# New instruction orders for a gated delta-rule attention and FP4 feed-forward kernel on one core, four steps moved to VectorE, and the inverse's products written contiguously

## Chip, cores and metric

The kernel runs on one core of a Trainium2 chip. The metric is the device time of one execution in microseconds, as the median over runs.

## What is computed

One pre-norm layer: x + attention(layernorm(x)), then x + ffn(layernorm(x)). There are 8 sequences of 1024 tokens with 256 features, all in float32.

```python
# attention: 16 heads of 16; q and k normalised to length 1
alpha = sigmoid(x @ Wg.T + bg); beta = sigmoid(x @ Wb.T + bb)
Sk = einsum('bhij,bhj->bhi', S, k_t)
S = a * (S - b * Sk[..., :, None] * k_t[..., None, :]) + b * v_t[..., :, None] * k_t[..., None, :]
o = einsum('bhij,bhj->bhi', S, q_t)          # one step; 1024 steps in sequence
# ffn: inputs and weights rounded to FP4 with one scale per 16 values
gate = fp4_linear(x, w_gate); y = fp4_linear(x, w_up)      # 256 -> 704
h = silu(gate) * y
return fp4_linear(h, w_down)                               # 704 -> 256
```

## The kernel before

The 1024 steps are cut into 64 chunks of 16 tokens. A chunk holds 16 tokens of 8 sequences, so it fills the 128 partitions. Within a chunk the recurrence is written as a triangular system: a table of decayed products of keys (`gram`, turned through DRAM into `lane` and then `ta`), its inverse in place in `ta`, a solve with the inverse on TensorE (`solve`), and an update of the state `S`.

A chunk m passes these stages, each a small function on one engine:

- **Input.** SP loads `xa`; ACT and POOL work out the layer norm (`spread_a`, `rstd_of_a`, `normal_a`); PE turns it (`turn_xn_a`) and projects it (`project_qk`, `project_vg`). POOL refines the key and query norms (`newton_steps`, eleven small instructions), finishes the gates (`gates`) and packs the scales (`pack_scales`). DVE turns the pack into lanes (`to_lanes`); half of the lanes is taken on ACT (`lanes_even`), half on DVE (`lanes_odd`); ACT makes `decay`, DVE scans it (`decay_scan`).
- **Inverse.** DVE scales the table (`decayed_gram`, `scaled_gram`) and inverts it in blocks of 2, then 4 (`fours_a` to `fours_d`), 8 (`eights_a` to `eights_d`) and 16 (`whole_a` to `whole_d`). A doubling is two products (`right`, `left`; lines 360 and 366) of w*w*w elements into `prod`, each followed by a sum. Of these the two small `left` products (`eights_c`) run on POOL. SP stores the result (`store_ta`) and loads it back in eight pieces (`load_tpa`).
- **State.** PE reads the state (`read_low`, `read_high`), ACT copies it, PE turns it (`turn_rd`), DVE scales it (`read_scaled`) and adds v (`residual`, which writes `R`). PE solves (`solve_low`, `solve_high`), ACT keeps `W` (`keep_w`), PE updates (`update_low`, `update_high`) and attends. POOL makes the keys with their decays (`key_ends`, which writes `kt`) and the decayed state (`state_decayed`); SP spreads `kt` into `ktz` in eight pieces (`place_keys`); DVE writes the new state (`state`).
- **Output and ffn.** `outputs`, `turn_o`, `attention_out`, `keep_x2`, a second layer norm (`spread_c`, `rstd_of_c`, `normal_c`), FP4 rounding (`x_max` to `x_out`), `gate_up_0` to `gate_up_2`, `silu`, `hidden`, FP4 rounding (`h_max` to `h_out`), `down_low` and `down_high`, `keep_out`, `store_out`.

Each engine has a `head` that is written out by hand for the first chunks, and a `turn(n)` that runs for n from 4 to 67, in which each stage is called for its own chunk (n + 3 down to n - 4). The order of the calls in `turn` is the order on that engine; engines meet only through semaphores, and an engine does nothing past a wait that is not met. `at_an_end(m)` marks the first and last 8 chunks, where waits that another wait implies are kept; in the middle they are left out.

In a turn of before, POOL calls `eights_c(n+1)`, then `newton_steps(n+2)` and `gates(n+2)`. DVE waits for those at `v_beta(n+1)` and `to_lanes(n+1)`, for ACT at `lanes_odd(n+1)`, and for `xn_c` at `x_max(n-2)`. SP calls `load_xa`, `place_keys(n-1)`, `store_gram(n+1)`, `store_ta(n)`, `load_xc`, `load_lane(n+1)`, `load_tpa(n)`, `store_out(n-4)`.

The product as it is written before (lines 354 to 367):

```python
def products(m, w):
    return prod[:, m * w ** 3:(m + 1) * w ** 3].rearrange("p (i k j) -> p i j k", i=w, k=w)
def right(eng, m, w):
    o = 2 * w * m
    return eng.tensor_tensor(products(m, w), cells(o, o + w, (ROW, w), (1, w), (0, w)),
                             cells(o + w, o + w, (0, w), (ROW, w), (1, w)), ALU.mult)
```

The innermost index of the output is k, whose step in `prod` is w elements; both inputs are read at a step of 0 or 1.

## Time and profile before

| | us |
|---|---|
| median of 3 runs | 1602.86 |
| lowest and highest | 1597.59, 1607.73 |
| the profiled execution | 1601.0 |
| its span | 1599.3 |

The span is what the profile covers; 1.7 us of the execution lie around it. The profile's mean granted clock of TensorE is 0.969 of full speed. Times in rows are microseconds from the span's start, unless a column says ns. The 64 turns of the kernel lie one behind another, and a turn takes some 23 us; a stretch of two turns shows nearly all that there is to see of the middle.

### The profile page before, as it was taken

Reading aid. Unit: us, or ns where it says so; the run is one execution under the profiler, and the core shown is the slowest. Engines: PE = TensorE matmul, PEld = TensorE weight load, DVE = VectorE, ACT = ScalarE, POOL = GpSimd, SP = SyncE. Lnnn points to the kernel's source line nnn. Section 1 sums busy time; section 2 is a strip of 40 time slices with the busy share of each in tenths; the row PEclk is TensorE's granted clock in tenths of the full one; section 3 lists DMA queues with packets and bytes.
Section 4 is the critical chain, followed back from the end, with each engine's and each line's share of the span. In section 5 each row is a group of like instructions: output and inputs, shape, how many; then the busy total and the mean of one; then the engine's idle time right before and its main releaser. Section 6 shows DMA issues by size and latency. Waiting matters only on the chain.

```text
span 1599.3 us, 98992 instructions
## 1 busy us (share of the span) xinstructions
PE 1476.1 (92%) x44706; PEld 991.6 (62%) x44706; DVE 1273.3 (80%) x3360; ACT 774.3 (48%) x2323; POOL 690.1 (43%) x1804
## 2 busy tenths in 40 slices
PE   5669999999999999999999999999999999999886
PEld 3446666666666666666666666666666666666553
DVE  5677888878888888887888888888888878888753
ACT  4344454554554455545545554554555455544321
POOL 4452544444454445435444543444454445434300
PEclk8769999999999999999999999999999999999897
DMA  3323334433333433333333334333333333333310
GB/s 110 74 38 68 77 60 79 76 69 67 74 80 59 78 75 77 60 77 77 67 70 75 79 58 79 75 78 58 74 80 72 66 74 78 59 74 75 61 22 10
DMA packets 467718, 110.34 MB, mean 69 GB/s; under 512 B 415968, under 2 KB 450400, under 8 KB 467296
## 3 DMA queue, kind: packets, MB, share of 16 engines
q1 hardware_dynamic: 467296, 104.01, 33.1%
q8 instruction: 350, 5.73, 1.5%
q14 instruction: 72, 0.59, 0.1%
HBM read 53.59 MB, written 41.94 MB: 60 GB/s over the span
## 4 chain that ended last, share of the span: by engine, by line
PE 36%; DVE 31%; POOL 7%; SPq 7%; issue 7%; DMA 6%; ACT 5%; ACTq 0%; DVEq 0%; POOLq 0%
PE ps_f L1036 13%; SPq L409 6%; PE ps_c L1000 4%; PE ps_f L1043 4%; PE ps_qk L1010 3%; PE ps_tr L1206 3%; DVE qh_r L1377 2%; DMA ktz<-kt 2%; DVE qh_amax L1359 2%; POOL prod L366 2%; DVE S L1569 2%; DVE qh_r L1372 2%; DVE ta L1586 2%; DVE prod L360 2%; PE ps_qk L1018 2%
## 5 line engine op out<-in xcount | busy, mean ns | idle before, releaser
L1036 PE MATMUL ps_f<-wguT,xqT 128*128 128x512 f32 (+1 forms) x768 | 360.3, 594 | 4.7 <-ACT xqT L804 1.1
L366 POOL TENSOR_TENSOR prod<-ta,mid 128x64 f32<-128x64 f32 x128 | 74.6, 607 | 477.5 <-DVE mid L1401 477.5
L1043 PE MATMUL ps_f<-wdT,hqT 128*128 128x256 f32 (+1 forms) x768 | 214.8, 408 | 7.9 <-DVE hid L1544 6.3
L1036 PEld LDWEIGHTS ps_f<-wguT,xqT 128*128 128x128 f32 x768 | 133.8, 193 | 98.2 <-issue 69.6
L804 ACT COPY xqT<-ps_c 128x256 f32<-128x256 f32 x64 | 23.9, 373 | 299.1 <-PE ps_c L974 299.1
L1043 PEld LDWEIGHTS ps_f<-wdT,hqT 128*128 128x128 f32 (+1 forms) x768 | 131.1, 190 | 47.2 <-issue 23.6
L1010 PEld LDWEIGHTS ps_qk<-W,ktz 128*32 128x32 f32 x8192 | 85.8, 112 | 109.4 <-issue 67.4
L1206 PE MATMUL ps_tr<-wprojT,oxT 128*128 128x512 f32 x256 | 135.0, 652 | 0.5 <-ACT oxT L787 0.5
L563 POOL TENSOR_TENSOR rn<-newton,rn 128x32 f32<-128x32 f32 x128 | 127.4, 996 | 10.6
L1000 PEld LDWEIGHTS ps_c<-R,tpa 32*32 32x32 f32 x8192 | 84.9, 107 | 73.2 <-issue 67.7
L1028 PEld LDWEIGHTS ps_qk<-KQ,KP 32*32 32x32 f32 x8192 | 84.7, 106 | 67.6 <-issue 59.3
L1000 PEld LDWEIGHTS ps_c<-W,tpa 32*32 32x32 f32 x8192 | 84.1, 106 | 59.7 <-issue 58.0
L1000 PE MATMUL ps_c<-R,tpa 32*32 32x16 f32 x8192 | 97.3, 181 | 24.3 <-DVE R L1700 14.2
L645 ACT ACTIVATE qh_m<-qh_r 128x704 f32<-128x704 f32 x64 | 50.6, 791 | 129.3 <-DVE qh_r L1372 129.3
L1010 PE MATMUL ps_qk<-W,ktz 128*32 128x32 f32 x8192 | 100.6, 201 | 12.8 <-DMA ktz<-kt 7.7
L1000 PE MATMUL ps_c<-W,tpa 32*32 32x16 f32 x8192 | 99.1, 181 | 13.4 <-issue 11.5
L1028 PE MATMUL ps_qk<-KQ,KP 32*32 32x32 f32 x8192 | 99.3, 195 | 11.3 <-ACT KQ L800 6.4
L1018 PE MATMUL ps_qk<-KQ,S 32*32 32x32 f32 x8192 | 99.3, 195 | 7.6 <-issue 4.3
L1018 PEld LDWEIGHTS ps_qk<-KQ,S 32*32 32x32 f32 x8192 | 84.3, 106 | 31.8 <-issue 26.5
L1359 DVE TENSOR_REDUCE qx_amax<-xn_c 128x16 f32<-128x256 f32 x64 | 26.9, 420 | 94.6 <-ACT xn_c L738 94.6
L360 DVE TENSOR_TENSOR prod<-ta 128x64 f32<-128x64 f32 (+1 forms) x192 | 95.6, 541 | 0.1
L530 POOL TENSOR_TENSOR gcm<-lane_mask,gam 128x16 f32<-128x16 f32 x64 | 13.8, 216 | 189.3 <-DVE gam L1533 189.3
(178 smaller groups left out, 3416.4 us busy)
## 6 DMA issues: line engine op xcount, KB each, us to landing
gram_dram<-gram SPq DMA_DIRECT2D x64, 256.0 KB, 3.5
lane<-gram_dram SPq DMA_DIRECT2D x64, 256.0 KB, 3.6
ta_dram<-ta SPq DMA_DIRECT2D x64, 256.0 KB, 4.6
tpa<-ta_dram SPq DMA_DIRECT2D x512, 32.0 KB, 2.7
xa<-in_x SPq DMA_DIRECT2D x64, 128.0 KB
xc<-in_x SPq DMA_DIRECT2D x64, 128.0 KB, 4.3
ktz<-kt SPq DMA_DIRECT2D x512, 16.0 KB
out_dram<-outb SPq DMA_DIRECT2D x64, 128.0 KB
```

The costliest lines, as they stand in the source:

```text
L360: return eng.tensor_tensor(products(m, w), cells(o, o + w, (ROW, w), (1, w), (0, w)), cells(o + w, o + w, (0, w), (ROW, w), (1, w)), ALU.mult)
L366: return eng.tensor_tensor(products(m, w), cells(o, o, (ROW, w), (1, w), (0, w)), y.unsqueeze(1).broadcast_to([P, w, w, w]), ALU.mult)
L409: sp.dma_start(ktz[p, b], kt[p]).then_inc(kt_placed, 16)
L563: own.step(nc.gpsimd.tensor_tensor(rn[:], newton[:], rn[:], ALU.mult))
L1000: last = nc.tensor.matmul(bank[quad(r), h * DH:(h + 1) * DH], tpa[quad(r), m & 1, h, which].rearrange("p o t -> p (o t)"), rows[quad(r), h ...
L1010: last = nc.tensor.matmul(ps_qk[quad(q), g:g + 2 * DH], ktz[:, b, cols], W[:, cols], start=True, stop=True)
L1018: last = nc.tensor.matmul(spread[quad(q), a, :, b], S[quad(q), a * B + b].rearrange("p o i -> p (o i)"), KQ[quad(q), m & 1, :, a, b * STEP ...
L1028: last = nc.tensor.matmul(ps_qk[quad(q), g:g + 2 * STEPS], KP[quad(q), a, b].rearrange("p o s -> p (o s)"), KQ[quad(q), m & 1, :, a, b * S ...
L1036: last = nc.tensor.matmul(FFN_BANKS[i][:, 0:hi - lo], xqT[:, c, :], wguT[:, c, lo:hi], start=(c == 0), stop=(c == KC - 1))
L1043: last = nc.tensor.matmul(ps_f0[:, 0:D], hqT[0:w, c, :], wdT[0:w, c, :], start=(c == 0), stop=(c == FC - 1))
L1206: last = nc.tensor.matmul(ps_tr[:], oxT[:, 1, c, :], wprojT[:, c, 0:2 * D], start=(c == 0), stop=(c == KC - 1))
L1359: return nc.vector.tensor_reduce(q["amax"][:, 0:n // FP4_BLOCK], blocks(src), AX_X, ALU.max, apply_absolute_value=True)
```

## The change

1. **Steps moved between engines.** `eights_c`, `key_ends` and `state_decayed` go from POOL to DVE, `lanes_even` from ACT to DVE. POOL keeps the layer norms' scales, `newton_steps`, `gates`, `pack_scales` and `chunk_decays`.
2. **The products.** `eights_a`, `eights_c`, `whole_a` and `whole_c` use new forms, `right_by_k` and `left_by_k`. They write `prod` from its first element to its last, and one of the two inputs is read at a step of 16 elements (`right_by_k`) or w elements (`left_by_k`).
3. **New orders** in `turn` on all five engines, and a new `head` on each. PE's turn begins at `gram_low(n+1)`, which before stood near its end, so the chunks that meet in it are the same ones; between the two halves of `solve`, `attend`, `update` and `read` stand other pieces. SP's `place_keys` is called for chunk n, before for n-1, and stands behind `load_tpa(n)`; `load_xa` is called for n+4; `load_lane` follows `store_gram` at once.
4. **PSUM banks.** The gram, the solve, the attend and the spread decays now share `ps_tr`; update, read and their transposes `ps_c0`; the projection of q and k `ps_qk`; v, g and b `ps_c1`; turned keys and the attention's output `ps_vg`. Waits follow the new neighbours: `solve_low` waits for `gram_ready` too, `key_ends` (now on DVE) waits for `kt_placed`, `place_keys` for `updated`.
5. In the head, the weights' FP4 rounding is spread anew between the steps of chunks 0 to 4, and SP loads the projection's weights ahead of the gate and up weights.

The same matmuls, copies and transfers are issued, in the same sizes.

```diff
+        def right_by_k(eng, m, w):
+            o = 2 * w * m
+            return eng.tensor_tensor(prod[:, m * w ** 3:(m + 1) * w ** 3].rearrange("p (i k j) -> p i k j", i=w, k=w),
+                                     cells(o, o + w, (ROW, w), (0, w), (1, w)),
+                                     cells(o + w, o + w, (0, w), (1, w), (ROW, w)), ALU.mult)
+        def left_by_k(eng, m, w):
+            o = 2 * w * m
+            y = mid[:, m * w * w:(m + 1) * w * w].rearrange("p (j k) -> p k j", k=w)
+            return eng.tensor_tensor(prod[:, m * w ** 3:(m + 1) * w ** 3].rearrange("p (i k j) -> p i k j", i=w, k=w),
+                                     cells(o, o, (ROW, w), (0, w), (1, w)),
+                                     y.unsqueeze(1).broadcast_to([P, w, w, w]), ALU.mult)
...
@@ gpsimd
-            def state_decayed(m):
-            def key_ends(m):
-            def eights_c(m):
...
             def turn(n):
-                at(n - 2, rstd_of_c)
-                at(n + 1, chunk_decays)
-                at(n - 1, state_decayed)
+                at(n + 1, newton_steps)
                 at(n + 3, rstd_of_a)
-                at(n, key_ends)
-                at(n + 1, eights_c)
-                at(n + 2, newton_steps)
-                at(n + 2, gates)
-                at(n + 2, pack_scales)
+                at(n + 1, gates)
+                at(n + 1, pack_scales)
+                at(n, chunk_decays)
+                at(n - 2, rstd_of_c)
@@ vector
+            def eights_c(m):
+                dve.wait_ge(eights_2, m + 1)
+                left_by_k(nc.vector, 0, 4)
+                left_by_k(nc.vector, 1, 4).then_inc(eights_3, 1)
+            def key_ends(m):
+                dve.wait_ge(kt_placed, 16 * B * m)
+                if at_an_end(m):
+                    dve.wait_ge(tok_ready, m + 1)
...
             def whole_a(m):
                 dve.wait_ge(eights_ready, m + 1)
-                right(nc.vector, 0, 8).then_inc(whole_1, 1)
+                right_by_k(nc.vector, 0, 8).then_inc(whole_1, 1)
@@ tensor
             def solve_low(m):
                 pe.wait_ge(tpa_loaded, 16 * B * (m + 1))
+                pe.wait_ge(gram_ready, min(m + 3, NT))
                 pe.wait_ge(r_ready, m + 1)
@@ sync
             def place_keys(m):
+                sp.wait_ge(updated, m)
                 if at_an_end(m):
```

Three places of the orders, in the middle of the run. On DVE before, the end of the inverse in a turn, from the sums of the 8-blocks on (`ta` is the inverse, `prod` and `mid` its products and sums, `pack` what POOL hands over; the first row waits for POOL's product, `vb` for POOL's gates):

```order
L1407 TENSOR_REDUCE ta<-prod 128x4x4 x2
L1691 TENSOR_TENSOR rg<-ps_c,tok 128x512
L360 TENSOR_TENSOR prod<-ta 128x8x8x8
L1700 TENSOR_TENSOR R<-vb,rg 128x256
L1401 TENSOR_REDUCE mid<-prod 128x64
L1711 TENSOR_TENSOR x<-ps_f,xc 128x256
L366 TENSOR_TENSOR prod<-ta,mid 128x8x8x8
L1492 TENSOR_SCALAR tok<-backT,pm 128x48
L1496 TENSOR_TENSOR vb<-ps_vg,pack 128x256
```

And on DVE in the changed kernel, the stretch that follows `residual` in a turn (`S_old`, `kt`, the first `lanev` and the small `prod<-ta,mid` are the moved steps; `kt` waits for `kt_placed`):

```order
L373 TENSOR_TENSOR prod<-ta 128x64 x2
L1496 TENSOR_TENSOR S_old<-S,gcs 128x512
L1366 TENSOR_REDUCE mid<-prod 128x32
L1506 TENSOR_SCALAR lanev<-packT,pm 128x80
L380 TENSOR_TENSOR prod<-ta,mid 128x64 x2
L1372 TENSOR_REDUCE ta<-prod 128x4x4 x2
L1521 SCALAR_TENSOR_TENSOR lanev<-packT,pm,lanev 128x80
L1528 TENSOR_TENSOR x<-ps_vg,xc 128x256
L373 TENSOR_TENSOR prod<-ta 128x512
L1537 SCALAR_TENSOR_TENSOR gam<-decay,seed 128x272
L1544 TENSOR_TENSOR kt<-raw,tok 128x256
```

In this stretch the inverse no longer waits for POOL, and one wait on a transfer (`kt_placed`) is new on DVE. On PE before, the rows ahead of the solve (its first row, `ps_c<-R,tpa`, waits for `R` and for the inverse's pieces; `hid` waits for `hq_ready`):

```order
L1206 MATMUL ps_tr<-wprojT,oxT 128x512 x2
L1028 MATMUL ps_qk<-KQ,KP 32x32 x32
L981 MATMUL ps_f<-ident,hid 128x128 x5
L981 MATMUL ps_f<-ident,hid 64x128
L974 MATMUL ps_c<-ident,xq 128x128 x2
L1000 MATMUL ps_c<-R,tpa 32x16 x32
L1036 MATMUL ps_f<-wguT,xqT 128x384 x2
L1000 MATMUL ps_c<-R,tpa 32x16 x32
```

And on PE in the changed kernel, from the first row of a turn to the gate and up products (the solve, `ps_tr<-R,tpa`, waits for `R`, the pieces and the gram's copy):

```order
L996 MATMUL ps_tr<-KQ,KP 32x32 x32
L1065 MATMUL ps_c<-ident,rdT 128x128 x4
L1074 MATMUL ps_vg<-woutT,oxT 128x256 x2
L996 MATMUL ps_tr<-KQ,KP 32x32 x32
L949 MATMUL ps_f<-ident,hid 128x128 x5
L949 MATMUL ps_f<-ident,hid 64x128
L942 MATMUL ps_f<-ident,xq 128x128 x2
L968 MATMUL ps_tr<-R,tpa 32x16 x32
L1004 MATMUL ps_f<-wguT,xqT 128x384 x2
```

Between the turning of the reads (`rdT`) and the solve that needs what DVE makes of it stood both halves of the gram, the long projection and the transposes; now there stand attention's output, one half of the gram and the transposes, and the gram's copy too has to be done before the solve. On SP before, one turn:

```order
L438 DMA out_dram<-outb 128x256
L401 DMA xa<-in_x 128x256
L409 DMA ktz<-kt 16x256 x8
L413 DMA gram_dram<-gram 128x16x32
L418 DMA ta_dram<-ta 128x512
L423 DMA xc<-in_x 128x256
L427 DMA lane<-gram_dram 128x512
L433 DMA tpa<-ta_dram 16x32x16 x8
```

And on SP in the changed kernel:

```order
L458 DMA out_dram<-outb 128x256
L415 DMA xc<-in_x 128x256
L419 DMA gram_dram<-gram 128x16x32
L426 DMA lane<-gram_dram 128x512
L430 DMA ta_dram<-ta 128x512
L435 DMA xa<-in_x 128x256
L444 DMA tpa<-ta_dram 16x32x16 x8
L454 DMA ktz<-kt 16x256 x8
```

The keys now follow the inverse's pieces instead of preceding the gram's store, and `load_lane` stands right behind the store whose landing it waits for.

## Rows read from the trace of the kernel before

**Rows 1.** Busy time in three stretches: stretch, its length, PE, PEld, DVE, ACT, POOL, clock, DMA

```profile
0.00:133.00 133.00, 86.89 (x2468) 60.00 (x2468) 85.48 (x193) 54.50 (x154) 54.38 (x142) 0.76 0.34 77
133.00:1507.00 1374.00, 1321.23 (x41177) 890.63 (x41177) 1144.23 (x3077) 698.97 (x2113) 628.53 (x1645) 1.00 0.37 71
1507.00:1600.00 93.00, 67.96 (x1064) 40.95 (x1062) 43.61 (x92) 20.85 (x58) 7.23 (x17) 0.83 0.09 21
```

**Rows 2.** PE in order of time: start, us, what, and idle time before it

```profile
810.95 0.60 PE L1190 MATMUL ps_c<-ident,rdT 128*128 128x128 f32 x4
...
815.48 0.38 PE L974 MATMUL ps_c<-ident,xq 128*128 128x128 f32 x2
816.20 0.72 PE L1000 MATMUL ps_c<-R,tpa 32*32 32x16 f32 x64 [0.34 <-DVE R L1700]
817.03 0.91 PE L1036 MATMUL ps_f<-wguT,xqT 128*128 128x384 f32 x2
...
833.62 0.60 PE L1190 MATMUL ps_c<-ident,rdT 128*128 128x128 f32 x4
```

**Rows 3.** Waits: who waited for whom, us in total, times, longest

```profile
DVE qx_amax L1359 <- ACT xn_c L738: 94.6, 63, 6.2
...
DVE vb L1496 <- POOL pack L568: 64.8, 59, 1.1
...
PEld ps_qk L1010 <- DMA ktz<-kt: 41.7, 43, 2.0
...
DVE lanev L1514 <- ACT lanev L722: 28.8, 61, 1.4
...
PE ps_c L1000 <- DVE R L1700: 14.2, 31, 1.0
```

**Rows 4.** POOL in order of time, the same turn

```profile
812.59 1.21 POOL L366 TENSOR_TENSOR prod<-ta,mid 128x64 f32<-128x64 f32 x2 [8.40 <-DVE mid L1401]
...
818.88 0.24 POOL L568 TENSOR_SCALAR pack<-pack 128x64 f32<-128x64 f32 x1
```

**Rows 5.** DVE in order of time: that turn's two waits, and a strided reading at the start

```profile
2.26 0.36 DVE L1391 TENSOR_REDUCE head_of<-ident 128x16 f32<-128x128 f32 x1
...
819.16 0.42 DVE L1496 TENSOR_TENSOR vb<-ps_vg,pack 128x256 f32<-128x256 f32 x1 [1.11 <-POOL pack L568]
...
823.32 0.42 DVE L1359 TENSOR_REDUCE qx_amax<-xn_c 128x16 f32<-128x256 f32 x1 [1.36 <-ACT xn_c L738]
```

**Rows 6.** DVE's groups by form: shapes, count, busy us, mean ns, idle before

```profile
L360 DVE TENSOR_TENSOR prod<-ta 128x512 f32<-128x512 f32 x64 | 69.8, 1091 | 0.1
...
L1610 DVE TENSOR_TENSOR ta<-ta,lanev 128x512 f32<-128x512 f32 x64 | 43.9, 685 | 0.1
...
L1700 DVE TENSOR_TENSOR R<-vb,rg 128x256 f32<-128x256 f32 x64 | 27.3, 426 | 0.1
...
L360 DVE TENSOR_TENSOR prod<-ta 128x64 f32<-128x64 f32 x128 | 25.7, 266 | 0.0
...
L1401 DVE TENSOR_REDUCE mid<-prod 128x32 f32<-128x128 f32 x64 | 17.7, 277 | 0.1
...
L1492 DVE TENSOR_SCALAR tok<-backT,pm 128x48 f32<-128x48 f32 x64 | 15.2, 238 | 0.1
```

**Rows 7.** SP's queue in order of time: start, us of issuing, transfer

```profile
801.59 4.83 SPq L433 DMA_DIRECT2D tpa<-ta_dram  x8
...
813.22 6.13 SPq L409 DMA_DIRECT2D ktz<-kt  x8
819.46 0.52 SPq L413 DMA_DIRECT2D gram_dram<-gram  x1
820.38 0.55 SPq L418 DMA_DIRECT2D ta_dram<-ta  x1
...
822.89 0.32 SPq L427 DMA_DIRECT2D lane<-gram_dram  x1
823.92 2.52 SPq L433 DMA_DIRECT2D tpa<-ta_dram  x4
```

More of the change, by code:

```diff
@@ new lines, in attend_high, with turn_xn_a, turn_kq @@
+            def attend_high(m):
+                if at_an_end(m):
+                    pe.wait_ge(w_ready, m + 1)
+                solve(m, H8, KQ_Q, W, ps_tr).then_inc(aw_done, 1)
+            def turn_xn_a(m):
+                pe.wait_ge(raw_ready, m)
+                if at_an_end(m):
+                    pe.wait_ge(xn_a_ready, m + 1)
+                    pe.wait_ge(squared, m)
+                transposed(ps_qk[:, 0:D], xn_a).then_inc(xn_a_turned, 1)
+            def turn_kq(m):
+                if at_an_end(m):
+                    pe.wait_ge(raw_ready, m + 1)
+                for k in range(2):
+                    for a in range(HALVES):
+                        c = k * D + a * P
+                        last = nc.tensor.transpose(ps_vg[:, c:c + P], raw[:, m & 1, c:c + P], ident[:])
+                last.then_inc(kq_turned, 1)
@@ L1499, in tokens_odd @@
+                nc.vector.tensor_tensor(blocks(xq[:]), blocks(qx["r"][:, 0:D]), over(qx["scale"][:, 0:NB_X], FP4_BLOCK), ALU.mult).then_inc(xq_ready, 1)
             def tokens_odd(m):
@@ new lines, in h_max, with outputs, h_scale @@
+            def h_max(m):
+                dve.wait_ge(hid_ready, m + 1)
+                block_max(qh, hid[:], F).then_inc(h_maxed, 1)
+            def outputs(m):
+                dve.wait_ge(aw_done, m + 1)
+                if at_an_end(m):
+                    dve.wait_ge(aw_half, m + 1)
+                nc.vector.tensor_tensor(o_tok[:], rg[:, KQ_Q], ps_tr[:, 0:D], ALU.add).then_inc(o_ready, 1)
+            def h_scale(m):
+                dve.wait_ge(h_maxed, m + 1)
+                block_scale(qh, F).then_inc(h_scale_ready, 1)
@@ L1822, in head @@
+                gu_a_take()
+                decayed_gram(3)
+                gu_a_out()
+                down_w_add()
+                outputs(1)
+                scaled_gram(3)
+                to_tokens(3)
                 x_max(0)
-                gu_a_take()
-                decay_scan(3)
-                to_tokens(2)
+                tokens_even(3)
+                state(1)
                 x_scale(0)
-                whole_d(2)
-                decayed_gram(3)
-                norm_sums(4)
@@ L1932, in turn @@
+                at(n - 1, outputs)
+                at(n - 3, h_scale)
                 at(n + 2, biased)
-                at(n - 1, state)
-                at(n - 3, h_max)
-                at(n - 3, h_scale)
-                at(n + 1, decayed_gram)
                 at(n - 3, h_inverse)
                 at(n - 3, h_grid)
+                at(n - 1, state)
+                at(n + 1, decayed_gram)
+                at(n - 2, x_grid)
+                at(n + 1, scaled_gram)
+                at(n - 3, h_add)
```

1493 lines of the change are left out of this document (724 added, 769 removed).

## The prediction

> **What bounds the kernel now.** I read the busy times by stretch first [rows 1], cut where PE turns the reads of chunk 3 (133 us) and of chunk 63 (1507 us). The reader is to see that the middle is nearly everything: 1374 us for 59 turns, so 23.29 us a turn. PE is busy 96% of it, at a granted clock of 1.00 in the same row; DVE is busy 83%. The head takes 133 us with PE busy 87 and DVE 85.5; the tail 93 us with PE busy 68.
>
> So PE looks like the bound, and the next view is PE in order of time over one turn [rows 2]. The turning of the reads starts at 810.95 and again at 833.62, a turn of 22.67 us. The two transposes of `xq` start at 815.48 and the solve behind them at 816.20, 0.72 us, though two transposes add only 0.22 (four take 0.60 in the first row, two 0.38, and the ends overlap with what follows). The solve waits for `R` from DVE and is followed after 0.83 us, some 0.15 more than its 0.72 less such an overlap. That is 0.5 + 0.15 = 0.65 us of stall, so PE's own work is 22.0 us a turn. The mean turn is 1.3 us longer, 76 us in all.
>
> Why does DVE come late, if it is busy only 83%? The table of waits [rows 3] names what it waits for: `xn_c` from ACT in 63 of 64 turns (94.6 us), `pack` from POOL 59 times (64.8), the lanes from ACT 61 times (28.8). A wait that comes back in every turn is a ring. POOL's and DVE's rows of one turn [rows 4, 5] show it: DVE's sum of the 4-blocks releases POOL's product at 812.59; POOL then runs it and the Newton steps until the gates at 818.88 to 819.12; DVE, which has waited 1.11 us, goes on at 819.16 with `vb`; the lanes go through ACT (28.8 over 61 waits, 0.47 us), then the decays and the normalised input follow on ACT, and DVE waits 1.36 us more before 823.32. These three are 1.11 + 0.47 + 1.36 = 2.9 us, and a turn of 22.67 less 2.9 leaves DVE 19.7 us of work, issue gaps included; its busy time in the middle, 1144 us over 59 turns, is 19.4 [rows 1]. I take 19.6. The ring, 22.5 us, is then as long as PE's work and a little longer. Two bounds of the same length, each waiting for the other at its odd moments, give the mean of 23.29. SP adds some: the keys land just when PE wants them, 43 waits and up to 2.0 us [rows 3].
>
> **The change part by part.** PE's instructions stay the same, so its work stays 22.0 us a turn.
>
> *Moved to DVE.* The decayed state is 512 elements, as `scaled_gram` is: 0.685 us [rows 6], less some 0.08 by which neighbours overlap, 0.60. The keys are 256 elements, as `R`: 0.43 less 0.08, 0.35. The even lanes are 80 elements, between `tok` at 48 (0.24) and `R`: 0.20 net. `eights_c` is two of the small products at 0.266 [rows 6], 0.35 with the wait for the sum ahead. Sum 1.5 us a turn, so DVE's work becomes 21.1 us. Against it, POOL leaves the ring: the 1.21 us of [rows 4] and the 5 us of Newton steps behind it no longer lie between two pieces of the inverse and `vb`, since the norms' guess is now made some 12 us before `pack` is wanted. ACT leaves it at the lanes. The waits of 1.11 and 0.47 us go; that for `xn_c` (x2, then ACT's passes, POOL's scale and ACT again) I estimate at 0.1 us at most, since 4 us of DVE's work now stand between x2 and `x_max`.
>
> *The products.* The two large ones take 1.09 us each; the same 512 elements with contiguous streams take 0.685 [rows 6]. The output was written at a step of 8 elements; now it is contiguous, but one input is read at a step of 16 or 8. The trace has one reading at a step of 16: the sum over 128 elements at the start takes 0.36 us [rows 5], the same size contiguous 0.277 [rows 6]. That is 0.62 ns an element, for 512 elements 0.32 us, which would make the new form 1.0 us. Bounds: 0.685 (the whole gap is regained) and 1.15 (the reading costs as much as the writing did, and a little more for the longer step). I take 0.85, between the one row that is near and the contiguous one: two large products give back 0.5 us a turn and DVE has 20.6 us of work for PE's 22.0. This matters only through DVE's slack.
>
> On this the Trainium skill, Advanced Engine Details and Errata, section SBUF Cachelines, says that full speed needs at least two hits on one 16-byte line. Both inputs' new steps leave a line with every element, so by that rule the new form costs as much as the old, 1.09; DVE would have 21.1 us of work and the turn would come to 22.6 by the same reckoning, 1551 us in all. The row on the sum over 128 elements agrees with it in kind, not fully in size.
>
> *The hand-overs.* With both engines in order, what counts is whether each comes in time. I laid the steps of PE's turn end to end from the first half of the gram (t = 0) and followed the four hand-overs that PE needs, with the trace's mean duration for each step between; the times below are such sums. (a) The reads are turned at 1.2. DVE scales them, does the lanes' transpose, the norm sums and `R`: 3.35. The solve stands at 3.8: slack 0.4. The gram's copy starts at 2.95 and ends at 3.5: slack 0.3. (b) `W`: the second half of the solve ends at 6.6, but ACT has the decays and the second layer norm's passes ahead until 7.7; ready 8.15, wanted 8.5. (c) The third gate and up product ends at 11.1; silu until 12.0, `hidden`, `h_max`, `outputs` until 14.2; wanted at 14.3. (d) `state` until 16.5, wanted at 16.7. Before, (a) failed in about half the turns. Now all four hold, but by 0.1 to 0.4 us only. So I don't expect 22.0 on average: I put 0.4 us of stall on a turn, a third of today's 1.3. A turn of 22.4 instead of 23.29 over 59 turns is -52 us. Bounds: 22.05 (-73 us) and 23.2 (-5 us).
>
> *SP.* Issuing in a turn: pieces 4.83, keys 6.13, four others 0.3 to 0.75 each [rows 7]; with waiting out the gram's landing (819.46 to 822.89, 3.4 us) and the inverse's (820.38 to 823.92, 3.5) one behind the other I get about 20 us of 22. It fits, and the keys land 13 us after the inverse is stored and 5 us before PE's update: the 43 waits of [rows 3] go. What is queued behind `load_lane` is the store of the inverse, wanted only a turn later. The table of the next chunk lands at t = 14, wanted at 16.5.
>
> *Head.* 133 us with DVE idle 47.5 of them [rows 1]. The weights' rounding, some 16 passes of 1.5 to 1.8 us, is spread anew, and POOL's product is gone from the chain of the first inverses. How much of the idle time goes I can't work out; the first 15 us are loading, and of the rest I take a third, -10 us. Bounds -25 and +8 (DVE's added 1.5 us in each of five chunks, nothing regained).
>
> *Tail.* 93 us, a chain through the last chunk's ffn that keeps its stages and loses nothing: 0, bounds -5 and +5.
>
> Sum against the profiled execution: 1601 - 52 - 10 = 1539 us. That execution lies 1.9 us under the median of 1602.86. A change within 1% (16 us) is about what a measurement of this kernel can't tell from none.
>
> **Rivals.** *PE's floor is reached*: all four hand-overs hold everywhere, -73, and the head gives 15: 1513. For it: ACT's, DVE's and PE's durations hardly vary in the trace. Against it: margins of 0.1 us, and DMA landings that vary by microseconds.
>
> *DVE is the new bound.* If the products gain nothing and each same-engine wait adds its gap, DVE needs 21.5 us, every late hand-over is passed on in full, and the turn is 23.0: -17 us, head 0: 1584. For it: 1.5 us are added to an engine that already made PE wait in half the turns. Against: 2.9 us of idle time leave.
>
> *The slower side: the keys' ring.* `key_ends` now waits on DVE for the last `ktz` piece, and 15 us of DVE's turn are queued behind it, `x_max`, `hidden`, `state` among them; before, only POOL waited. From the inverse's end: store 3.5, `xa` 0.45, pieces 4.83, keys 6.13, landing about 2, together 17 us; then 3.5 us of DVE's work until the next inverse's end: a ring of 20.5 us. It decides from 22 us on. The issue times contain single pieces of up to 1.4 us where 0.6 is usual; if a full queue or slower landings make the ring 24 us, the middle gains 0.7 us a turn, +42, and with nothing from the head: 1643.
>
> **How the numbers follow.** Forecast (22.2 to 22.7 us a turn) 0.58, floor 0.10, DVE bound 0.20, keys' ring 0.12. The likeliest gives 1539; the range reaches from the floor to just past DVE's bound: 1510 to 1590. Faster by over 1% is a time under 1587: the forecast, the floor and a little of DVE's case, 0.72; within 1% 0.17; slower 0.11.
>
> **What would show it.** Right: PE busy in the middle up from 96% to over 98%, a turn of about 22.4 us; POOL no longer in DVE's waits, DVE's idle mostly before `hid`, for silu; large products at 0.7 to 1.0 us; hardly a wait of PE on `ktz`. Wrong: a wait of DVE's `kt` on the transfer of `ktz` in most turns (the keys' ring), large products at 1.09 and PE waiting for `R`, `W` or `o_tok` in most turns (DVE's bound), or a stretch before the third chunk's reads longer than 133 us.

## The result and the profile after

| | before | after |
|---|---|---|
| median of the runs, us | 1600.22 (4 runs) | 1548.90 (4 runs) |
| lowest and highest | 1595.39, 1607.73 | 1544.73, 1550.81 |
| span of the profiled execution | 1599.3 | 1549.1 |

The ratio is 0.9678, with a 95% interval of 0.9646 to 0.9709: 51 us faster. The prediction was 1539, range 1510 to 1590. The size is right within 10 us, but the largest term, the middle, came out 18 us smaller than forecast, and part of that was made up elsewhere.

The stretches are cut at the same two events as in [rows 1]: where PE turns the reads of chunk 3, and 59 turns later. (The prediction calls the second one chunk 63. It is chunk 62; the 59 turns are right.) Columns as in [rows 1].

```profile
0.00:123.00 123.00, 85.05 (x2539) 57.85 (x2540) 94.54 (x227) 57.95 (x162) 51.07 (x141) 0.81 0.38 84
123.00:1463.00 1340.00, 1313.28 (x41125) 877.47 (x41112) 1237.20 (x3362) 688.30 (x2039) 533.19 (x1396) 1.00 0.37 73
1463.00:1550.00 87.00, 65.00 (x1065) 40.09 (x1063) 44.20 (x93) 20.86 (x58) 4.19 (x12) 0.84 0.09 22
```

The head is 10 us shorter (133 to 123), the middle 34 (1373.6 to 1339.2 between the exact starts, so 23.28 to 22.70 us a turn), the tail 6 (92.5 to 86.7). PE is busy 98% of the middle, DVE 92%, or 21.0 us a turn where it was 19.4. The chain that ended last says the same; it was PE 36%, DVE 31%, POOL 7% before.

```profile
PE 83%; DVE 5%; issue 3%; DMA 3%; SPq 3%; POOL 2%; ACT 1%; DVEq 0%; ACTq 0%; POOLq 0%
```

PE in order of time, against [rows 2]: the solve stands right behind the two transposes, with no bracket for an idle time, and the next turn's solve starts at 922.32. This turn is 22.17 us long.

```profile
899.84 0.38 PE L942 MATMUL ps_f<-ident,xq 128*128 128x128 f32 x2
900.15 0.73 PE L968 MATMUL ps_tr<-R,tpa 32*32 32x16 f32 x64
900.80 1.56 PE L1004 MATMUL ps_f<-wguT,xqT 128*128 128x384 f32 x4
...
922.00 0.38 PE L942 MATMUL ps_f<-ident,xq 128*128 128x128 f32 x2
```

DVE's waits over the whole run, against [rows 3]: the 64.8 us for POOL's `pack` are down to 7.0 in 3 waits, the 28.8 for ACT's lanes are gone, that for `xn_c` is down from 94.6 to 32.4, and the transfer of the keys, which DVE now waits for, holds it up 5 times. The largest is now that for PE's turned reads.

```profile
DVE rg L1466 <- PE ps_c L1065: 44.7, 58, 2.1
...
DVE qx_amax L1324 <- ACT xn_c L766: 32.4, 56, 5.1
...
DVE kt L1544 <- DMA ktz<-kt: 3.3, 5, 0.9
```

The turn of DVE that answers to [rows 5] has one short wait left; `vb` starts without any:

```profile
904.05 0.42 DVE L1551 TENSOR_TENSOR vb<-ps_c,pack 128x256 f32<-128x256 f32 x1
...
906.90 0.42 DVE L1324 TENSOR_REDUCE qx_amax<-xn_c 128x16 f32<-128x256 f32 x1 [0.41 <-ACT xn_c L766]
```

POOL in order of time, against [rows 4]: the Newton steps are done long before `pack` is finished, with the layer norm's scales between.

```profile
910.94 0.22 POOL L554 TENSOR_SCALAR newton<-newton 128x32 f32<-128x32 f32 x1
...
918.81 0.35 POOL L571 TENSOR_SCALAR pack<-scaled_b 128x32 f32<-128x32 f32 x1
```

PE's waits in the middle (123 to 1463 us):

```profile
PE ps_c L978 <- issue: 9.0, 14, 1.6
PE ps_tr L968 <- issue: 5.7, 11, 0.9
PE ps_c L986 <- issue: 4.3, 10, 0.9
...
PE ps_f L942 <- DVE o_tok L1621: 1.8, 2, 1.4
...
PE ps_tr L968 <- DVE R L1486: 0.9, 1, 0.9
```

`R` held PE up 31 times over the whole run before [rows 3]. Now it is 3 times, one of them in the middle. The list counts only pauses of more than 0.15 us. The median step from the last matmul on `xq` to the first of the solve shows the same gain in every turn: 0.43 us before, 0.20 now. What is left is "issue": idle time of PE ahead of a small matmul for which the profile names no releaser, not a semaphore and not a transfer. It lies in the update (L978), the solve (L968) and the read (L986), each a run of 64 matmuls of 16 or 32 columns, mostly between two matmuls of the same run.

To see how much of it there is, I took from the trace the step from each matmul to the next, the median step of each kind of neighbours, and summed what was more than 0.15 us above it, in the middle:

| us in the middle | before | after |
|---|---|---|
| inside a run of equal matmuls | 32.3 | 30.1 |
| between two runs (a hand-over) | 27.0 | 5.7 |
| the rest, a turn | 22.28 | 22.09 |

Here "inside" and "between" are pauses that stand out against the median; a delay that comes in most turns is in "the rest". The gain of 34 us is 21 of pauses between runs, 11 in the rest (0.19 x 59), which the shorter step into the solve alone would cover (0.23 x 59 = 13), and 2 inside the runs.

DVE's groups by form, against [rows 6]:

```profile
L380 DVE TENSOR_TENSOR prod<-ta,mid 128x512 f32<-128x512 f32 x64 | 69.4, 1084 | 2.1
L373 DVE TENSOR_TENSOR prod<-ta 128x512 f32<-128x512 f32 x64 | 65.2, 1019 | 0.1
...
L1496 DVE TENSOR_TENSOR S_old<-S,gcs 128x512 f32<-128x512 f32 x64 | 43.8, 685 | 0.0
...
L1544 DVE TENSOR_TENSOR kt<-raw,tok 128x256 f32<-128x256 f32 x64 | 26.0, 407 | 3.5 <-DMA ktz<-kt 3.3
...
L1506 DVE TENSOR_SCALAR lanev<-packT,pm 128x80 f32<-128x80 f32 x64 | 18.4, 288 | 0.1
```

The `right` product went from 1091 to 1019 ns, `left` stayed at 1084. The moved steps cost what the rows of before said (685 and 407 ns; for the lanes 288).

SP in order of time, against [rows 7], and its waits over the whole run:

```profile
902.28 0.54 SPq L415 DMA_DIRECT2D xc<-in_x  x1
902.86 0.44 SPq L419 DMA_DIRECT2D gram_dram<-gram  x1
906.31 0.32 SPq L426 DMA_DIRECT2D lane<-gram_dram  x1
908.19 0.32 SPq L430 DMA_DIRECT2D ta_dram<-ta  x1
908.55 0.43 SPq L435 DMA_DIRECT2D xa<-in_x  x1
910.22 5.64 SPq L444 DMA_DIRECT2D tpa<-ta_dram  x8
915.91 5.46 SPq L454 DMA_DIRECT2D ktz<-kt  x8
921.41 0.58 SPq L458 DMA_DIRECT2D out_dram<-outb  x1
```

```profile
SPq L426 <- DMA gram_dram<-gram: 220.0, 61, 5.2
SPq L444 <- DMA ta_dram<-ta: 130.6, 62, 4.4
...
SPq L458 <- DVE outb L1703: 58.0, 4, 16.8
```

Before, SP waited 351.0 us, 5.5 us a turn, for `outb` between the inverse's pieces and the keys. That wait, which my text doesn't name, stands in SP's order ahead of the keys and held them back; it is nearly gone.

### The profile page after: what moved, and what is told of

Read it like the earlier page. It is cut to its first block, busy times and chain, and to the rows that moved or that the text cites. A ratio compares the mean times of both kernels' runs of the same rounds, so it can differ in the third digit from the quotient of the medians.

```text
span 1549.1 us, 99104 instructions
## 1 busy us (share of the span) xinstructions
PE 1463.3 (94%) x44706; PEld 975.4 (63%) x44706; DVE 1375.9 (89%) x3680; ACT 767.1 (50%) x2259; POOL 588.5 (38%) x1548
## 3 DMA queue, kind: packets, MB, share of 16 engines
q8 instruction: 350, 5.73, 1.6%
## 4 chain that ended last, share of the span: by engine, by line
PE 83%; DVE 5%; issue 3%; DMA 3%; SPq 3%; POOL 2%; ACT 1%; DVEq 0%; ACTq 0%; POOLq 0%
PE ps_f L1004 20%; PE ps_f L1011 13%; PE ps_tr L968 10%; PE ps_qk L1195 7%; PE ps_c L978 5%; PE ps_c L986 5%; PE ps_tr L996 5%; PE ps_c L1130 4%; PE ps_f L949 3%; PE ps_vg L1074 3%; PE ps_c L1065 2%; PE ps_f L942 2%; PE ps_vg L1152 2%; PE ps_qk L942 1%; DMA gram_dram<-gram 1%
## 5 line engine op out<-in xcount | busy, mean ns | idle before, releaser
L1195 PE MATMUL ps_qk<-wprojT,oxT 128*128 128x512 f32 x256 | 131.1, 636 | 6.1 <-ACT oxT L811 6.1
L978 PEld LDWEIGHTS ps_c<-W,ktz 128*32 128x32 f32 x8192 | 86.4, 111 | 74.3 <-issue 74.1
L968 PEld LDWEIGHTS ps_tr<-W,tpa 32*32 32x32 f32 x8192 | 81.9, 106 | 73.5 <-issue 38.8
L996 PEld LDWEIGHTS ps_tr<-KQ,KP 32*32 32x32 f32 x8192 | 83.9, 106 | 68.7 <-ACT gcs L717 45.6
L968 PEld LDWEIGHTS ps_tr<-R,tpa 32*32 32x32 f32 x8192 | 83.2, 106 | 61.2 <-issue 55.8
L986 PEld LDWEIGHTS ps_c<-KQ,S 32*32 32x32 f32 x8192 | 84.7, 106 | 52.4 <-issue 38.2
L978 PE MATMUL ps_c<-W,ktz 128*32 128x32 f32 x8192 | 103.0, 200 | 12.0 <-issue 11.5
L968 PE MATMUL ps_tr<-R,tpa 32*32 32x16 f32 x8192 | 96.5, 181 | 14.4 <-issue 6.6
L986 PE MATMUL ps_c<-KQ,S 32*32 32x32 f32 x8192 | 100.3, 195 | 9.6 <-issue 7.3
L537 POOL TENSOR_TENSOR ln_a<-ln_a,inv_d 128x1 f32<-128x1 f32 x64 | 26.3, 411 | 198.9 <-ACT junk L643 198.9
L996 PE MATMUL ps_tr<-KQ,KP 32*32 32x32 f32 x8192 | 98.3, 195 | 2.5 <-ACT gcs L717 1.4
L380 DVE TENSOR_TENSOR prod<-ta,mid 128x64 f32<-128x64 f32 (+1 forms) x192 | 97.7, 537 | 2.2
L968 PE MATMUL ps_tr<-W,tpa 32*32 32x16 f32 x8192 | 94.8, 181 | 3.7 <-issue 2.2
```

What stands on the lines that cost most here:

```text
L380: return eng.tensor_tensor(prod[:, m * w ** 3:(m + 1) * w ** 3].rearrange("p (i k j) -> p i k j", i=w, k=w), cells(o, o, (ROW, w), (0, w), ...
L968: last = nc.tensor.matmul(bank[quad(r), h * DH:(h + 1) * DH], tpa[quad(r), m & 1, h, which].rearrange("p o t -> p (o t)"), rows[quad(r), h ...
L978: last = nc.tensor.matmul(ps_c0[quad(q), g:g + 2 * DH], ktz[:, b, cols], W[:, cols], start=True, stop=True)
L986: last = nc.tensor.matmul(spread[quad(q), a, :, b], S[quad(q), a * B + b].rearrange("p o i -> p (o i)"), KQ[quad(q), m & 1, :, a, b * STEP ...
L996: last = nc.tensor.matmul(ps_tr[quad(q), g:g + 2 * STEPS], KP[quad(q), a, b].rearrange("p o s -> p (o s)"), KQ[quad(q), m & 1, :, a, b * S ...
L1195: last = nc.tensor.matmul(ps_qk[:], oxT[:, 1, c, :], wprojT[:, c, 0:2 * D], start=(c == 0), stop=(c == KC - 1))
```

## The experiments

The question is where 18 us of the middle's predicted gain stayed (52 predicted, 34 measured), and which part of the change gave the 34. Each kernel is timed against the kernel before on its own chip. "Inside", "between" and "rest" are the three rows of the table above.

| kernel | us | ratio (95%) | a turn | inside | between | rest |
|---|---|---|---|---|---|---|
| before | 1600.22 | 1 | 23.28 | 32.3 | 27.0 | 22.28 |
| after | 1548.90 | 0.9678 (0.9646 to 0.9709) | 22.70 | 30.1 | 5.7 | 22.09 |
| a_strided_products | 1546.19 | 0.9641 (0.9592 to 0.9690) | 22.68 | 30.8 | 3.8 | 22.10 |
| b_allwaits | 1605.59 | 1.0030 (1.0001 to 1.0060) | 23.40 | 45.3 | 22.7 | 22.24 |
| b_ring_on_dve | 1613.33 | 1.0051 (1.0025 to 1.0077) | 23.62 | 48.0 | 24.8 | 22.38 |
| a_allwaits | 1563.26 | 0.9736 (0.9687 to 0.9785) | 23.03 | 50.3 | 4.6 | 22.10 |
| a_eights_on_pool | 1567.20 | 0.9764 (0.9716 to 0.9812) | 23.03 | 44.8 | 4.4 | 22.19 |
| a_keys_late | 1561.84 | 0.9768 (0.9713 to 0.9824) | 23.13 | 48.1 | 12.2 | 22.10 |
| a_waits_on_pe | 1558.82 | 0.9691 (0.9652 to 0.9731) | 22.97 | 46.4 | 4.1 | 22.12 |
| a_waits_elsewhere | 1552.92 | 0.9660 (0.9626 to 0.9693) | 22.73 | 32.6 | 5.2 | 22.09 |
| a_pe_waits_twice | 1629.23 | 1.0179 (1.0137 to 1.0220) | 24.07 | 99.3 | 8.6 | 22.24 |
| a_one_piece | 1543.31 | 0.9602 (0.9573 to 0.9631) | 22.61 | 27.6 | 5.1 | 22.06 |
| a_keys_twice | 1792.26 | 1.1171 (1.1109 to 1.1233) | 26.91 | 32.5 | 68.7 | 25.19 |
| a_scaled_twice | 1567.13 | 0.9796 (0.9739 to 0.9853) | 22.99 | 20.5 | 2.9 | 22.60 |

**The products' form alone (a_strided_products).** The changed kernel with the old products:

```diff
-                right_by_k(nc.vector, 0, 8).then_inc(whole_1, 1)
+                right(nc.vector, 0, 8).then_inc(whole_1, 1)
```

and so for the other five calls.

> The changed kernel with the old forms of the products (output at a step of 8 or 4, inputs at a step of 0 or 1). The trace of the changed kernel shows the two large products at 1.02 and 1.08 us, before 1.09 and 1.08. Theory: the new form gives 0.07 us of VectorE's turn and nothing of the time, so the time stays within 3 us of 1549. Rival: VectorE's slack is so small that 0.07 us a turn counts in full, +4 us, 1553.

1546 us, and the turn is the same within 0.02 us. Its large products take 1081 (`right`) and 1089 ns (`left`). The new form saves some 60 ns on the one that reads its second input across the rows and nothing on the other, and the time doesn't change.

**All waits written out (a_allwaits).** Several other experiments move steps, after which waits that are left out in the middle would be needed. So they carry all waits, and this is their control.

```diff
         def at_an_end(m):
-            return m < 8 or m >= NT - 8
+            return True
```

> The changed kernel with every chunk's waits written out, where it leaves out those that another wait implies in chunks 8 to 55. It is the base for the other edits of the changed kernel. Both theories: these waits are met before they are reached, so the time stays within 3 us of 1549 us (ratio to the kernel before 0.968, give or take 0.003).

A miss, and a useful one: 14 us more by the medians, 9 by the ratios, though each added wait is implied by another one. In the profiled execution it all lies inside the runs of matmuls (30.1 to 50.3); the hand-overs got no worse.

**Which engine's waits (a_waits_on_pe, a_waits_elsewhere).** The same edit, once for the tensor engine's steps alone and once for those of the other four:

```diff
+        def in_all(m):
+            return True
...
             def gram_low(m):
                 pe.wait_ge(gc_ready, max(m - 1, 0))
-                if at_an_end(m):
+                if in_all(m):
```

> The changed kernel with the waits that it leaves out in its middle turns written out again, on the tensor engine alone. Writing them out on every engine took it from 1549 to 1563 us, and the trace put the whole gain in time into stretches of the tensor engine inside its blocks that no semaphore explains (30 to 50 us). Theory (each further semaphore instruction in the tensor engine's own stream is paid there, because that engine is the bound): 1560 to 1566 us, and 45 to 52 us in such stretches. Rival (it is the helpers' streams, which then hand over later): 1547 to 1552 us.

> The other half of the same split: all waits are written out on the sync engine, GpSimd, ScalarE and VectorE, and the tensor engine keeps the changed kernel's. Theory (the tensor engine's own stream pays): 1546 to 1553 us, 28 to 34 us of unexplained stretches. Rival (the helpers pay): 1560 to 1566 us.

1558.8 and 1552.9 us. The intervals of their ratios overlap, so the times alone don't decide it, and 1558.8 lies just under the 1560 that was expected. The profiled executions point to PE: 46.4 us inside the runs with the waits on PE, 32.6 with the waits elsewhere, where the changed kernel has 30.1, and a middle of 1355.5 us against 1340.8. But the one was the slowest of its four executions (1563.9 us) and the other the fastest (1547.8), so this difference is somewhat too large. The next experiment settles the direction.

**Waits that can't hold (a_pe_waits_twice).** All waits on the tensor engine, and each of them again right behind:

```diff
             def turn_xq(m):
                 pe.wait_ge(xq_ready, m + 1)
+                pe.wait_ge(xq_ready, m + 1)
```

(a step's line shown as an example; so for all 50 lines with such a wait.)

> The changed kernel with all waits on the tensor engine, each of them written twice. The second is always met already, so it can hold nothing up; it adds some 35 semaphore instructions a turn to that engine's stream, about 2250 in all. Theory (an instruction more in that stream costs what the first 432 did, 16.3 us / 432 = 38 ns, whether it waits or not): 85 us over the 1559 us of the kernel with single waits, 1620 to 1660 us, the added time in stretches inside the blocks or ahead of them that name nothing. Rival (a met wait is free, and the 432 cost what they did because some really held): 1555 to 1570 us.

1629 us, 70 us over the kernel with single waits. The pages of the profiles count 99536 (a_waits_on_pe) and 101272 instructions, so it is 1736 further ones, not 2250, at 70.4 / 1736 = 41 ns each (45 by the ratios). The first 432 had cost 16.3 us of the profiled middle, 38 ns each, but only 10 us by the medians and 2 by the ratios, so this number alone is weak. All 2168 together cost 80 us over the changed kernel, by medians and by ratios: 37 ns each. A second wait on the same value can't hold anything up, so it is the instruction that costs. PE's waits (123 to 1463 us):

```profile
PE ps_c L991 <- issue: 27.8, 40, 1.2
PE ps_tr L973 <- issue: 26.9, 38, 1.3
PE ps_c L983 <- issue: 8.5, 18, 1.0
```

These are the read, the solve and the update of this kernel. The idle time doesn't stand where the waits stand, ahead of a block, but inside the next run of many small matmuls, in pieces of up to 1.3 us. The instruction queue on the profile's page grows with PE's stream. It had 350 packets in the changed kernel, each 5.73 MB / 350 = 16 KB, and has 358 here (packets, MB, share):

```profile
q8 instruction: 358, 5.87, 1.5%
```

By the Trainium skill, Perfetto Trace Analysis, section The 4-stage abstract model, an instruction is 64 bytes. 350 packets of 16 KB are then 89,600 instructions, and PE's 44706 matmuls and as many weight loads are 89,412: the trace agrees. So do the 8 further packets (2048 instructions for 2168 waits), and with 864 instructions more on the other engines (a_waits_elsewhere) the queue stays at 350.

**Moving two steps alone, in the old order (b_ring_on_dve, control b_allwaits).** My reading of [rows 3 to 5] was a ring through POOL and ACT. This takes both off POOL and ACT and leaves the orders: `eights_c` goes to VectorE right ahead of `eights_d`, `lanes_even` right ahead of `lanes_odd`.

```diff
@@ vector, turn
+                at(n + 1, lanes_even)
                 at(n + 1, lanes_odd)
...
+                at(n + 1, eights_c)
                 at(n + 1, eights_d)
```

> The kernel before with all waits written out, and of the change only this: eights_c and lanes_even on VectorE, each just ahead of the step that waits for it, in the old form. Theory of the ring: GpSimd's 1.2 us and two hand-overs leave the ring that set the turn; VectorE gets 0.5 us of work; the old orders keep xn_c's wait and the late R. The turn falls by 0.3 to 0.5 us: 1570 to 1583 us, a third to a half of the gain. Rival: without the new orders VectorE is only made busier and TensorE waits for R as before: 1595 to 1615 us.

> The control for the kernel that takes POOL's product and ACT's lanes over to VectorE in the old order: the kernel before with every left-out wait written again, nothing moved. Theory now (moving those two steps gains nothing in the old order, since PE waits for R there whatever feeds the ring, and further semaphore instructions cost PE time): 1608 to 1618 us, the same as the 1613 us of the kernel with the steps moved. Rival (the moved steps did gain 15 us and the waits hid it): 1625 to 1632 us.

1613 against 1606 us; the control came out 2 us under its own range. Moving the steps gains nothing: 8 us more by the medians, 3 by the ratios, whose intervals overlap. PE waits as long at its hand-overs (24.8 against 22.7 us). The control's waits of PE (123 to 1463 us) show where it waits, the solve as before:

```profile
PE ps_c L1000 <- issue: 17.6, 32, 1.2
PE ps_c L1000 <- DVE R L1700: 8.2, 22, 0.7
```

The moved kernel took only a part of POOL out of the ring. The Newton steps and the gates still stand between DVE and its `vb`. DVE's waits in it (133 to 1507 us):

```profile
DVE hid L1531 <- ACT gate L728: 75.8, 58, 2.3
DVE qx_amax L1338 <- ACT xn_c L723: 71.1, 58, 2.5
DVE vb L1475 <- POOL pack L563: 27.4, 57, 1.2
```

In the control these are 28.3, 79.5 and 64.6 us, and 42 us of waits for the lanes and for POOL's product are gone. So DVE saved 88 us of waits, did more work of its own, and waited 47 us longer for silu. Opening this part of the ring doesn't shorten the turn; what the ring as a whole was worth is not shown. The two controls also compare the orders with all waits in place: 1605.6 against 1563.3 us. In the old order the added waits cost 5 us, in the new one 9 to 14, and the difference between the orders is 42 us (47 by the ratios).

**One step back to POOL, in the new order (a_eights_on_pool, control a_allwaits).**

```diff
@@ gpsimd, turn
                 at(n, chunk_decays)
+                at(n, eights_c)
                 at(n - 2, rstd_of_c)
@@ vector, turn
-                at(n, eights_c)
```

> The changed kernel, all waits written out, with the two small left products (eights_c) back on GpSimd, between chunk_decays and rstd_of_c. Theory of the ring: GpSimd has its Newton steps behind it when they come, so only the two hand-overs and 1.2 us instead of 0.4 come into the inverse; VectorE waits about 0.6 us a turn there, the hand-overs to ScalarE's W and to silu had 0.4 us of slack, so 0.2 to 0.6 us a turn are lost: 1561 to 1585 us. Rival: the new orders alone made the gain and the engine of this step is of no weight: within 3 us of 1549.

1567 us, 4 over its control, with intervals that overlap widely. DVE waits for it in every turn, over the whole run:

```profile
DVE ta L1382 <- POOL prod L380: 34.5, 62, 2.1
```

That is 0.56 us each time, and the turn stays at 23.03. Had I read the wait alone, I would have charged 34 us for it. The table shows what became of it: the rest grows by 0.09 us a turn (5 us), and the pauses inside the runs shrink by as much (50.3 to 44.8). From both sides, then, where this product runs matters little.

**The keys' place on SP (a_keys_late, control a_allwaits).**

```diff
             def turn(n):
+                at(n - 1, place_keys)
                 at(n - 1, load_xc)
...
                 at(n, load_tpa)
-                at(n, place_keys)
                 at(n - 4, store_out)
```

> The changed kernel with all waits written out and with the keys at their old place in SP's turn, ahead of the gram's store and one turn later. Its control is the changed kernel with all waits, 1563 us. Theory (SP's new order took away the tensor engine's 43 waits on ktz and part of what stands between the gram and the update; now the keys are issued after the update wants them, and key_ends on VectorE waits for them): at least 1 us a turn, 1620 to 1720 us, with VectorE waiting for ktz at kt in most turns. Rival (SP's order is worth nothing, the keys had slack): 1560 to 1568 us.

1562 us, as the control within the intervals, though late hand-overs rise from 4.6 to 12.2 us: a miss, from reading chunk numbers instead of the sequence. A turn ends with the inverse's pieces, the keys and the output; a call for n-1 at the start of the next turn lies behind the output's store only, one DMA later. The same holds for the change itself: before, the keys also came behind the pieces, with the output and `xa` between. The long pause was SP's wait for `outb`, and here it is 144.1 us over the run, against 351.0 before:

```profile
SPq L458 <- DVE outb L1702: 144.1, 55, 16.8
```

**How near the keys' ring is (a_keys_twice).**

```diff
+                    sp.dma_start(ktz_twin[p, b], kt[p]).then_inc(kt_placed, 16)
+                for b in range(B):
+                    p = slice(b * STEPS, (b + 1) * STEPS)
                     sp.dma_start(ktz[p, b], kt[p]).then_inc(kt_placed, 16)
```

The waits on `kt_placed` count the added transfers too.

> Each of the eight key pieces is also copied into a second buffer that nobody reads, issued ahead of the piece that counts: 8 more DMAs in SP's turn of 22.7 us, in which it now waits for semaphores for about 9 us. At about 0.6 us of SP for one DMA, SP's work rises by about 5 us and the keys land about 5 us later. The rival of the prediction (a ring of key_ends, the keys' DMAs and the waits on their landing, put at 20.5 us of a 22.0 us turn): 25.5 us a turn, so 59 x 2.8 = 165 us more, 1700 to 1730 us. Theory (the ring has the slack that the after trace shows, only 3.3 us of VectorE's waits in all name it, but it isn't far): 1550 to 1620 us.

1792 us, beyond both. SP in order of time, and what DVE waits for (whole run):

```profile
900.64 5.32 SPq L445 DMA_DIRECT2D tpa<-ta_dram  x8
906.01 5.66 SPq L455 DMA_DIRECT2D ktz_twin<-kt  x8
911.71 7.50 SPq L458 DMA_DIRECT2D ktz<-kt  x8
```

```profile
DVE kt L1548 <- DMA ktz<-kt: 234.7, 59, 7.2
```

DVE waits 4.0 us in each turn at `kt`, which looks like the keys' ring. The chain that ended last says otherwise. It is four fifths SP's queue and its transfers, with 1% for DVE's `kt`:

```profile
SPq 56%; DMA 24%; DVE 8%; issue 5%; PE 4%; ACT 1%; POOL 1%; ACTq 0%; DVEq 0%; POOLq 0%
```

SP hardly waits for an engine any more (200 to 1400 us):

```profile
SPq L427 <- DMA gram_dram<-gram: 163.0, 44, 4.8
SPq L445 <- DMA ta_dram<-ta: 96.9, 45, 4.6
SPq L431 <- DVE ta L1376: 10.6, 16, 1.1
```

What decides is SP's own turn, one step behind another. In means over the middle: the inverse's pieces 5.1, the twin keys 6.1, the keys 6.3, the gram's store until it lands 4.2, the inverse's 3.3, and 1.5 for the rest, together 26.5 of the 26.9 us. In the changed kernel the same sum is 20.2 of 22.7 (5.47, 6.07, 4.17, 3.06 and 1.42), so 2.5 us more fit. The finished inverse lies 0.6 us, in the mean, before SP comes to store it, so the ring through `kt` needs about 26.3 us here. Less the 6.3 us that were added, that is 20.0 in the changed kernel: both are near the turn, and SP's own is the first to reach it. In this kernel the granted clock between 200 and 1400 us is 0.93, where the changed kernel has 1.00, so what the table shows for it holds some of that too.

**Fewer transfers (a_one_piece).** Leaves out seven of eight pieces of the inverse and of the keys:

```diff
-                for b in range(B):
+                for b in range(1):
```

in `load_tpa` and `place_keys`, with the waits on their counts to match.

> Leaves out seven of the eight pieces in which the inverse is put into its padded place, and seven of the eight in which the keys are: 14 of SP's DMAs a turn, nothing else. Theory (the order no longer leaves the tensor engine waiting for SP, and the stretches inside its blocks belong to its own stream): 1543 to 1551 us. Rival 1 (the keys' ring through SP still sets some of the turn, and the 30 us inside the blocks come from DMA traffic or from SP's queue): 1505 to 1530 us.

1543 us, at the lower edge of what the theory gave. In the same set of runs it is 10 us under a_waits_elsewhere, with intervals that just touch, and the traces show 5 to 7 us of it in the middle (1334.2 against 1339.2 and 1340.8). 896 DMAs less are worth that; 27.6 us stay inside the runs. Traffic and SP's queue are at most a small part of them.

**The slack of the reads' hand-over (a_scaled_twice).**

`rg_twin` is a new buffer of twice the size of `rg`.

```diff
-                nc.vector.tensor_tensor(rg[:].rearrange("p k (h i) -> p (k h) i", h=H), ...
+                for to in (rg_twin[:, m & 1], rg[:]):
+                    last = nc.vector.tensor_tensor(to.rearrange("p k (h i) -> p (k h) i", h=H), ...
```

> VectorE scales the reads twice, first into a second buffer that nobody reads, then as now: 512 elements, about 0.6 us more on VectorE in each turn, between the turned reads and R. Theory (the hand-over of R to the solve has the slack that I worked out, 0.4 us, and VectorE's work of 21 us becomes 21.6 under PE's 22.1): 0.1 to 0.4 us more a turn, 1555 to 1575 us, with PE waiting for R at the solve again. Rival 1 (VectorE bounds the turn, all is passed on): 0.6 us a turn, 1583 to 1590 us. Rival 2 (more slack than worked out): 1546 to 1552 us.

1567 us, and 0.29 us a turn for 0.6 us of DVE, as expected in size. The waits of PE (123 to 1463 us) name `R` 9 times and `o_tok`, some 11 us of DVE's turn further on, in most turns:

```profile
PE ps_f L943 <- DVE o_tok L1624: 8.0, 34, 0.4
...
PE ps_tr L969 <- DVE R L1489: 2.8, 9, 0.9
```

Steps too short for this list tell more. In the changed kernel the solve followed 0.31 us behind the start of the transposes of `xq` (the rows of PE above), here 0.50:

```profile
908.63 0.38 PE L943 MATMUL ps_f<-ident,xq 128*128 128x128 f32 x2
909.13 0.74 PE L969 MATMUL ps_tr<-R,tpa 32*32 32x16 f32 x64
```

So it is in most turns: the median step into the solve went from 0.20 to 0.40 us, and that into the transposes of `o_tok` from 0.11 to 0.47. Together that is 0.56 of the 0.6 us that were added, and the rest grows by 0.51. So most of DVE's delay reaches PE; the turn grows by only 0.29 because the pauses inside the runs fall from 30.1 to 20.5 us, 0.16 a turn, and those between them by 0.05. Why waiting for data shortens those pauses isn't shown.

No run is clearly faster than the changed kernel as it is. a_strided_products equals it, and a_one_piece leaves work out.

## Why the prediction was right, and where its sum was off

- **PE's own work, 22.0 us a turn.** Right: the rest is 22.09.
- **The middle, -52 us; measured -34.** The step that failed is the one that took the mean turn's 1.3 us over PE's work (76 us in all) for two engines waiting for each other. By the trace of before only 27.0 of it are pauses at hand-overs, and 0.28 x 59 = 17 come back in most turns; 32.3 lie inside runs of matmuls, for which the profile names nobody. The new order left those nearly as they were (30.1). So the term "0.4 us of stall on a turn" was mis-sized: it measured (30.1 + 5.7) / 59 = 0.61, of which only 0.10 are hand-overs. With 32.3 kept, the same reasoning would have said 22.0 + 0.55 + 0.1 = 22.65, where the trace has 22.70.
- **The four hand-overs.** They hold: `R` fails once and `o_tok` twice in the middle. The slack at `R` was worked out as 0.4 us and is 0.40: in the changed kernel the solve starts 0.55 us behind the end of `R` in the median turn, where PE really waits for it 0.15 us behind it, and of 0.6 us more 0.2 came through there. The slack at `o_tok` was put at 0.1; there is hardly any, since of the 0.4 us still left 0.36 came through.
- **DVE's work, 20.6 or 21.1 us.** 21.0 busy. The moved steps' prices were right. The products' was wrong: 0.85 us predicted, 1.02 and 1.08 measured. As I had written, by the Trainium skill (Advanced Engine Details and Errata, SBUF Cachelines) the new form would cost as much as the old. The trace agrees for `left` (1.08) and nearly for `right` (1.02); the row on the strided sum, which gave 1.0 us, was the one to follow. Since DVE isn't the bound, a_strided_products shows that it was worth nothing either way. That rule's total, 1551 us, is the closest number in my text, but by luck: another cause set the time.
- **Why the order pays.** I blamed the ring through POOL and ACT. For POOL's product and ACT's lanes that is refuted: taking them out in the old order gains nothing, and putting the product back in the new one costs some 4 us, within the noise. The Newton steps' part of the ring was not tried alone, nor were `key_ends` and `state_decayed`. With all waits in both, the orders (with what else moved) are worth 42 to 47 us. Whether PE's order or DVE's does it is open: they share banks and chunk offsets and can't be changed singly without a new head.
- **SP and the keys.** The keys are in time and PE's 43 waits are gone, as predicted. The reason was incomplete: SP no longer waits 5.5 us a turn for `outb` ahead of them. SP's own turn was put at about 20 us and is 20.2; the keys' ring was put at 20.5 and is about 20.0. a_keys_twice shows that such a bound is 2.5 us away, and that SP's own turn comes first, by some 0.6 us: the rival named only the second of them. Its price rested on slow pieces of up to 1.4 us; the trace of before has single ones of 2.0, but they didn't decide the turn.
- **DVE as the bound (1584).** Fell. As expected, POOL is hardly in DVE's waits and PE is busy 98%; not as expected, DVE's longest wait is for the turned reads and not for silu. DVE still idles 1.7 us a turn in the middle. Even so the case was nearer than that looks: of 0.6 us more on DVE, 0.56 reach PE, which is what this rival said of every late hand-over.
- **PE's floor (1513).** Not reached, though the hand-overs nearly hold; the 30 us inside the runs are most of the difference.
- **The head, -10 us.** Measured -10.0, from an estimate of a third that had nothing exact behind it: luck. The same head takes 121 to 125 us in most other variants of the changed kernel. DVE's busy time there rose from 85.5 to 94.5 us in a shorter stretch, as moved work would have it; I didn't test it further.
- **The tail, 0 within 5.** Measured -6, just outside. It gave back a third of what the middle lacked, and that too was luck; the same tail takes 87.7 us in b_allwaits and 92.5 in the kernel before, so the term is rough.

The turn ended in the forecast's case, 22.2 to 22.7 us, at its upper edge.

## What to carry to other kernels

Before charging the gap between an engine's work and the turn to late hand-overs, split it: the idle time inside runs of equal instructions, where the profile names "issue", stayed when the order changed (32.3 and 30.1 us). On a tensor engine that issues tens of thousands of small matmuls, leave out each wait that another wait implies: each was worth 37 to 45 ns here. A wait seen in every turn isn't a cost until the engine that bounds the turn is late for it: half a microsecond a turn on POOL's product moved the time by some 4 us, within the noise. And where a transfer seems late, look at the whole turn of the queue that issues it before blaming the engine that waits. And read an order as a cycle: a step moved from the end of one turn to the start of the next has hardly moved.

## What the runs showed of the hardware

- A semaphore wait that is already met costs the tensor engine about 40 ns in this kernel (41 to 45 over the 1736 of a_pe_waits_twice, 37 over all 2168), and the time appears later, as pauses of up to 1.3 us inside runs of 64 matmuls. The Trainium skill, Advanced Engine Details and Errata, section Sequencer and Instruction Queues, says that other engine instructions can be read and queued while a control instruction executes; here that doesn't hide it. On the other four engines the written-out waits cost nothing that can be told (ratio 0.9660 against 0.9678).
- That the pauses come from the supply of instructions fits what was seen: PE's stream is what fills the instruction queue, more instructions made more of them, and waiting for data made fewer. It isn't shown. A kernel with fewer instructions and the same matmul work would test it and wasn't tried.
- A tensor_tensor of 512 float32 values on VectorE takes 1.02 to 1.09 us where either one input or the output takes a step beyond its neighbour at each element, and 0.685 where all are contiguous or repeated.
- Eight small DMAs take SP 6.1 us to issue in the mean over the middle, and 6.3 right behind eight others (a_keys_twice). The median one takes 0.59 us in both; single ones take 1.0 to 2.0, so one turn's sum (5.4 to 7.5) isn't to be relied on.
